# Later reads of the first pass, a reordered ACT queue, and row sums on PE in a graph layer on one Trainium2 core

## The chip, the cores and the metric

The kernel runs on one core of a Trainium2 chip. The metric is the device time of one execution in microseconds. The core's engines are PE (TensorE, matmuls), DVE (VectorE), ACT (ScalarE), POOL (GpSimd, which also issues the indirect DMAs) and SP (SyncE, which issues the other DMAs). Each engine works through its own queue of instructions in order, and the queues meet at semaphores written by hand.

## The reference, cut to what matters

```python
xn = _layernorm(x, axis=-1)                       # x: 3125 rows of 256
x = x + gnn(xn, src, dst, edge_weight) + mix(xn[None])[0]
x = x + ffn(_layernorm(x, axis=-1)[None])[0]

# gnn: support = xn @ weight; 53125 edges: out[src] += support[dst] * edge_weight; out + b
# mix: q, k, v = split(xn @ Wqkv.T); q, k = elu(.) + 1; kv = k^T v and ksum over all rows
#      (8 heads of 32); t = q kv / (q ksum + 1e-6)
#      x1 = layer_norm(t + xn) * g1 + b1; h = gelu(x1 @ W1.T + b1); y = h @ W2.T + b2
#      layer_norm(y + x1) * g2 + b2
# ffn: logits = x @ gate_w + gate_b; top 2 of 16 experts, softmax weights
#      expert_out = relu(x @ w1[e] + b1[e]) @ w2[e] + b2[e]   (256 -> 512 -> 256)
#      y = x + weighted sum of the two; (y - mean) / sqrt(var + eps) * gamma + beta
```

Everything is float32.

## The kernel before, in words

The 3125 rows make 25 tiles of 128. The work has these stages, in order.

**Sorting and messages.** The edges are sorted by target tile on the chip with one-hot matrices: `onehot` (line 901, DVE) builds two one-hot matrices for four edges' columns, `values` (line 544, ACT) scales them by weight and by edge number with eight activations, and `sort` (line 1511, PE) adds the product of each into a bank. A sorted list of 440 messages of 128 edges follows: POOL gathers 128 rows of `support` (`gather`, line 458), DVE builds a selection matrix (`select`, line 989), PE multiplies the two (`message`, line 1554), and DVE adds the result to the rows `xa` (`add` in `turn_dve`, line 1048). A turn is 16 messages; there are 27 turns and half a turn. In each engine's queue a turn is an order written out by hand: at message k come the steps whose number is k. PE's message k waits, for even k, until message k-5 has been added (turns below 20). DVE adds message k-2 at its step k and waits, for even numbers, for the message after it too. The indices of a quarter turn are copied by DVE (`indices`, line 985) after the same quarter of the turn before has been multiplied, and POOL's gathers wait for them. Turns 0 to 19 also sort 16 edge columns each, and every four turns DVE counts and places the edges of the next chunk in lumps of small instructions (`counting`, line 1133: buckets and counts in one turn, bucket starts and a scan in the next, places in the third, nothing in the fourth).

**The mixer's first pass** runs beside turns 0 to 9 for two tiles a turn (five tiles come ahead of turn 0). Per tile: PE makes k and q (`KQ`, line 1486, at message 0 and 7), ACT takes exponential and ReLU of them (`elu_parts`, line 527), DVE joins these to elu + 1 (`kq_`, line 894, at messages 2 and 9: `PASS1_AT`), PE makes v (`V_`, line 1492, messages 3 and 10), ACT copies it (`v_copy`), PE adds k^T v to its sums and transposes q (`KVQ`, line 1498, messages 8 and 14: `KV_AT`), ACT copies the transposed q (`qT_copy`, line 538), and SP stores it. V and the transposed q share a bank: `V_(t)` waits for `qT_copy(t - 1)`. ACT's queue in such a turn is `front_act` (line 575). DVE gathers the sums once in turn 10 (`kv_sums`, line 949).

**The mixer's second pass** runs one tile a turn in turns 10 to 15 (`turn_act`, line 613) and one a half turn from turn 16 on (`half_tiles`, line 317; `half_step`, line 1156, for DVE; `half_pe`, line 1676, for PE; `half_norm` and `half_gelu`, lines 623 and 631, for ACT). Per tile: PE multiplies q by the sums (`mix_t`), DVE divides, adds and takes the statistics (`start_0` to `start_5`), ACT takes the square root for this tile's first norm and the tile before's second norm in one instruction (`mix_sqrt`, line 591; the engine reloads its table between root and GELU), DVE takes the reciprocal (`rsqrt`, line 1029, event by event) and the shift (`start_6`), ACT normalises (`mix_norm`), PE transposes (`mix_x`, line 1568), ACT scales (`mix_x1T`), PE makes h (`mix_h`), ACT takes GELU, PE makes y (`mix_y`, line 1583, which waits until DVE has read the y before, `finish_2`), and DVE finishes the tile (`finish_0` to `finish_3`).

**The router** takes top two of 16 experts per row, and places all 6250 pairs of row and expert into 64 tiles of 128 slots, each of one expert. At its end DVE builds one-hot matrices in five groups (lines 1314 to 1318), PE multiplies them in 50 products (line 1723), and DVE works out the slots. The experts of the 64 tiles are multiplied early (line 1717), and copied into `etab` at line 1320, after the five groups. `slots_ready` then starts the expert loop on all engines. SP reads `etab` and loads the w2 matrices of four tiles ahead (line 430); their tile `w2s` shares its memory with the router's one-hot matrices.

**The expert loop**: POOL gathers 128 token rows (line 472), PE transposes them (`XT`, line 1727), multiplies by w1 (`HH`, line 1734) and w2 (`YY`, line 1743), DVE weighs the result, POOL scatters it to the array `y_rows` in HBM.

**The last pass**, in eight groups of 2, 4, 4, 4, 4, 3, 2 and 2 tiles (`TG`): SP loads each row's two results; DVE adds them (`add_rows`, line 1402), takes the statistics (`last_stats`), and after ACT's square root the scales (`scales`, line 1417); ACT normalises (`last_norm`, line 706); POOL multiplies by gamma in the first five groups and DVE in the others (`finish`, line 1425); POOL adds the residual (line 509), and SP stores. DVE's order, which sets the pass:

```python
for i in range(NG):
    add_rows(i)
    if i >= 1:
        scales(i - 1)
    last_stats(i)
    if i >= 2:
        finish(i - 2)
```

## Time and profile before

| | us |
|---|---|
| median of 3 runs | 1156.81 |
| lowest and highest | 1153.15, 1160.22 |
| the profiled execution's own time | 1155.44 |
| span from its first to its last instruction | 1152.6 |
| busy in the span: PE, DVE, POOL, ACT | 924.7, 837.4, 620.2, 553.3 |
| mean granted clock of PE | 0.918 |

All times within the trace are from the start of the span. The first pass lies from 149 to 401 us, the second from 421 to 782, the messages end at 803, the router runs until 847, the expert loop until 1099 and the last pass until the end. A bracket at the end of a row of the timeline says how long the engine sat idle before that instruction, and what ended the wait. "x4" counts the instructions merged into a row; a float32 product shows as two records. The granted clock is a share of 2.4 GHz: 1.00 is that level and 0.50 is 1.2 GHz, and a stretch with both shows a mean. A DMA issued by SP is not busy time of an engine. The chain of waits follows the work that ended last back to the start, and shares out the span by what it passed through.

### The profile page before, as it was taken

Reading aid. Unit: us, or ns where it says so; the run is one execution under the profiler, and the core shown is the slowest. Engines: PE = TensorE matmul, PEld = TensorE weight load, DVE = VectorE, ACT = ScalarE, POOL = GpSimd, SP = SyncE. Lnnn points to the kernel's source line nnn. Section 1 sums busy time; section 2 is a strip of 40 time slices with the busy share of each in tenths; the row PEclk is TensorE's granted clock in tenths of the full one; section 3 lists DMA queues with packets and bytes.
Section 4 is the critical chain, followed back from the end, with each engine's and each line's share of the span. In section 5 each row is a group of like instructions: output and inputs, shape, how many; then the busy total and the mean of one; then the engine's idle time right before and its main releaser. Section 6 shows DMA issues by size and latency. Waiting matters only on the chain.

```text
span 1152.6 us, 19349 instructions
## 1 busy us (share of the span) xinstructions
PE 924.7 (80%) x4772; PEld 758.9 (66%) x4772; DVE 837.4 (73%) x2709; ACT 553.3 (48%) x1536; POOL 620.2 (54%) x613
## 2 busy tenths in 40 slices
PE   0798897998889769888889987888259999999910
PEld 0587565676677558667677765657139999999900
DVE  8968368788779888998876898877924555445567
ACT  0776454464455437556666555532613333333333
POOL 0000446675666667676754777774025665665646
PEclk9999998999899899998988999989559999999955
DMA  6032222332233233333443555536536777776562
GB/s 224 18 128 71 81 69 83 96 106 87 85 103 96 79 106 109 109 94 101 133 128 121 186 183 179 166 101 95 161 105 194 214 207 208 214 218 198 182 245 102
DMA packets 97871, 155.24 MB, mean 135 GB/s; under 512 B 16099, under 2 KB 68429, under 8 KB 97666
## 3 DMA queue, kind: packets, MB, share of 16 engines
q0 software_dynamic: 27264, 74.55, 23.4%
q1 hardware_dynamic: 70530, 79.81, 20.9%
q8 instruction: 31, 0.51, 0.2%
q14 instruction: 46, 0.38, 0.1%
HBM read 129.59 MB, written 24.72 MB: 134 GB/s over the span
## 4 chain that ended last, share of the span: by engine, by line
PE 53%; DVE 24%; issue 9%; ACT 5%; DMA 4%; DVEq 4%; POOL 2%; SPq 0%; POOLq 0%; ACTq 0%
PE bank L1740 10%; PE bank L1748 9%; PE bank L1514 9%; PE bank L1559 8%; DVE xa L1060 4%; PE bank L1489 4%; DVE sel L990 3%; DMA g<-support,idxw 2%; PE bank L1483 2%; POOL g L461 1%; DVE O L905 1%; PE bank L1731 1%; PE bank L1503 1%; PE bank L1723 1%; DVE nmr L1422 1%
## 5 line engine op out<-in xcount | busy, mean ns | idle before, releaser
L461 POOL DMA_INDIRECT g<-support,idxw x440 | 443.7, 1008 | 348.9 <-DVE idxw L987 235.7
L1559 PE MATMUL bank<-g,sel 128*128 128x256 f32 x880 | 270.9, 403 | 67.4 <-DVE xa L1060 49.0
L1514 PE MATMUL bank<-OV,L 128*128 128x256 f32 x832 | 246.1, 400 | 17.5 <-ACT OV L550 11.5
L1559 PEld LDWEIGHTS bank<-g,sel 128*128 128x128 f32 x880 | 162.3, 200 | 113.5 <-issue 70.4
L1060 DVE TENSOR_TENSOR xa<-xa,bank 128x256 f32 x440 | 180.4, 410 | 25.3 <-PE bank L1559 17.4
L1514 PEld LDWEIGHTS bank<-OV,L 128*128 128x128 f32 x832 | 164.4, 200 | 48.7 <-ACT OV L550 17.7
L548 ACT ACTIVATE OV<-O,wt 128x128 f32<-128x128 f32 x416 | 161.2, 393 | 24.5 <-DVE O L905 24.5
L990 DVE TENSOR_SCALAR sel<-cs,win 128x128 f32<-128x128 f32 x440 | 149.5, 355 | 9.2 <-issue 7.3
L550 ACT ACTIVATE OV<-O,eid 128x128 f32<-128x128 f32 x384 | 150.6, 392 | 0.0
L687 ACT ACTIVATE hT<-bank,b1s 128x128 f32<-128x128 f32 x256 | 73.2, 368 | 147.2 <-PE bank L1740 147.2
L1740 PEld LDWEIGHTS bank<-x2T,w1c 128*128 128x128 f32 x1024 | 125.9, 194 | 3.2
L1740 PE MATMUL bank<-x2T,w1c 128*128 128x128 f32 x1024 | 126.2, 277 | 0.0
L1748 PE MATMUL bank<-w2s,hT 128*128 128x256 f32 x512 | 120.9, 379 | 0.0
L477 POOL DMA_INDIRECT y_rows<-yo,si x64 | 63.8, 997 | 89.6 <-DVE gi L1356 41.7
L1371 DVE SCALAR_TENSOR_TENSOR yo<-bank,ws,zo 128x256 f32<-128x256 f32 x64 | 30.9, 483 | 99.8 <-PE bank L1748 99.8
L472 POOL DMA_INDIRECT gx<-xn,gi x64 | 63.0, 984 | 69.3 <-DVE gi L1356 53.6
L1748 PEld LDWEIGHTS bank<-w2s,hT 128*128 128x128 f32 x512 | 92.4, 190 | 9.9
L905 DVE TENSOR_TENSOR L<-bank,lohi 128x512 f32<-128x512 f32 x104 | 70.6, 679 | 4.4 <-PE bank L1514 3.5
L905 DVE TENSOR_TENSOR O<-bank,lohi 128x512 f32<-128x512 f32 x104 | 70.4, 677 | 0.0
L898 DVE SCALAR_TENSOR_TENSOR kq<-Er,Rr 128x512 f32<-128x512 f32 x25 | 17.3, 691 | 53.2 <-ACT Rr L531 53.2
L541 ACT ACTIVATE qT<-bank 128x256 f32<-128x256 f32 x25 | 9.6, 384 | 93.6 <-PE bank L1505 93.6
L1376 DVE COPY w1c<-w1s 128x1024 f32 x64 | 44.2, 693 | 13.0 <-PE bank L1740 12.3
(283 smaller groups left out, 1316.5 us busy)
## 6 DMA issues: line engine op xcount, KB each, us to landing
w2s<-in_w SPq DMA_DIRECT2D x64, 512.0 KB, 4.2
w1s<-in_w SPq DMA_DIRECT2D x16, 512.0 KB, 4.2
g<-support,idxw POOLq DMA_INDIRECT x440, 2.8
mr<-mixrec SPq DMA_DIRECT2D x25, 256.0 KB
w1s<-y_rows SPq DMA_DIRECT2D x4, 1024.0 KB, 10.1
mixrec<-qT SPq DMA_DIRECT2D x25, 128.0 KB, 1.9
xn<-u SPq DMA_DIRECT2D x5, 640.0 KB, 4.2
mixrec<-xr SPq DMA_DIRECT2D x12, 256.0 KB, 2.4
```

Of the source, the lines that this page charges most:

```text
L461: pool.indirect_dma_start(out=g[:, j, :], out_offset=None, in_=support[:, :], in_offset=bass.IndirectOffsetOnAxis(ap=idxw[:, j:j + 1], axi ...
L477: pool.indirect_dma_start(out=y_d[:, :], out_offset=bass.IndirectOffsetOnAxis(ap=si[:, k:k + 1], axis=0), in_=yo[:, k, :], in_offset=None) ...
L548: last = A(OV[:, j, 0, :], O[:, j, :], ACT.Copy, scale=wt[:, i:i + 1])
L550: last = A(OV[:, j, 1, :], O[:, j, :], ACT.Copy, scale=eid[:, i:i + 1])
L687: last = A(hT[:, k % 2, c, :], B[1 + k % 2][:, c * P:(c + 1) * P], ACT.Relu, bias=b1s[:, ds(e * 4 + c, 1)])
L905: last = TTo(dst_, biota[:, 0:P].unsqueeze(1).broadcast_to([P, BW, P]), lohi[:, tab, a:a + BW].unsqueeze(2).broadcast_to([P, BW, P]), ALU. ...
L990: TS(sel[:, k, :], iota, win[:, 1, k:k + 1], win[:, 0, k:k + 1], ALU.is_equal, ALU.mult).then_inc(s["selections"], 1)
L1060: TTo(xt(b), xt(b), region(turn, k), ALU.add).then_inc(s["message_added"], 1)
L1514: mm(bsort[:, 0:2 * P], L[:, j, :], OV[:, j, :, :].rearrange("p a b -> p (a b)"), start=False, stop=False, skip_group_check=True).then_inc ...
L1559: mm(region(turn, k), sel[:, k, :], g[:, k, :], start=True, stop=True).then_inc(s["message_product"], 1)
L1740: last = mm(B[1 + k % 2][:, f * P:(f + 1) * P], w1c[:, k % 2, c * F + f * P:c * F + (f + 1) * P], x2T[:, k % 2, c * P:(c + 1) * P], start= ...
L1748: last = mm(B[5 + k % 2][:, 0:D], hT[:, k % 2, c, :], w2s[:, k, c, :], start=(c == 0), stop=(c == 3))
```

## The change

Four things change.

- **First pass**: DVE's kq steps go to messages 4 and 11, PE's KV steps to 9 and 15. On ACT the second tile's `elu_parts` goes ahead of the first tile's `qT_copy`.
- **Second pass**: in turns 10 to 15 ACT's root goes ahead of the third batch of valued edges, and normalising behind it. In the half turns ACT's order becomes root, batch, normalise, batch, x1T, GELU instead of batch, root, normalise, x1T, batch, GELU. On DVE `rsqrt`, `start_6`, `finish_2` and `finish_3` come one message later, on PE `mix_x` and `mix_h` one message later.
- **Early w2 loads**: `w2s` gets memory of its own; `etab` is copied after the first one-hot group, with a semaphore of its own, for which SP waits instead of `slots_ready`.
- **Last pass**: PE adds the two rows of each tile with two products by the identity into a PSUM bank; the statistics, ACT's normalising and DVE's multiplication by gamma, now for all groups, work on that bank, and POOL only adds the residual. The first step of DVE's loop falls away, and `scales(i - 1)` comes after `last_stats(i)`. Groups 4 to 7 use banks again and wait for the multiplication of an earlier group.

```diff
@@ -26,7 +26,8 @@
 NG = len(TG)
-GAMMA_ON_POOL = 5
+FIRST_BANK = (0, 1, 3, 5, 7, 9, 11, 12)
+BANKS_OF = {4: 0, 5: 1, 6: 2, 7: 2}
 XW = D + 2
@@ -44,7 +45,7 @@
 STATS_AT = 5
-KQ_AT, PASS1_AT, V_AT, KV_AT = (0, 7), (2, 9), (3, 10), (8, 14)
+KQ_AT, PASS1_AT, V_AT, KV_AT = (0, 7), (4, 11), (3, 10), (9, 15)
 COUNT_AT, TABLE_AT = (13, 14, 16, 17, 18, 19), 21
@@ -205,6 +206,7 @@
         b2s = sb("b2s", [P, E, D], f32)
+        w2s = sb("w2s", [P, 4, 4, D], f32)
         b1s = sb("b1s", [P, E * 4], f32)
@@ -219,25 +221,26 @@
...
-        w2s = sb("w2s", [P, 4, 4, D], f32)
...
@@ -299,6 +302,11 @@
             return u[:, ds(t * D, D)]
+
+        def summed(g_, t):
+
+            i = t - TG[g_][0]
+            return B[(FIRST_BANK[g_] + i // 2) % 8][:, i % 2 * D:(i % 2 + 1) * D]
@@ -420,7 +428,7 @@
             w2v = w2.rearrange("e (c p) h -> e p c h", p=P)
-            sp.wait_ge(s["slots_ready"], 1)
+            sp.wait_ge(s["tile_experts_known"], 1)
             eregs = [sp.alloc_register(f"sp_e{k}") for k in range(4)]
@@ -499,13 +507,7 @@
                 rows_ = u[:, a * D:b * D]
-                if i < GAMMA_ON_POOL:
-                    after(pool, "t_normed", i)
-                    by_tile = rows_.rearrange("p (t c) -> p t c", c=D)
-                    nc.gpsimd.tensor_tensor(by_tile, by_tile, vec[:, 4, :].unsqueeze(1).broadcast_to([P, b - a, D]), ALU.mult).then_inc(s["t_gamma_pool"], 1)
-                    after(pool, "t_gamma_pool", i)
-                else:
-                    after(pool, "t_times_gamma", i - GAMMA_ON_POOL)
+                after(pool, "t_times_gamma", i)
                 nc.gpsimd.tensor_tensor(rows_, rows_, xa[:, a * D:b * D], ALU.add).then_inc(s["t_finished"], 1)
@@ -578,8 +580,8 @@
                 later(turn, 2)
+                elu_parts(t + 1)
                 qT_copy(t)
-                elu_parts(t + 1)
                 later(turn, 3)
@@ -613,19 +615,27 @@
                     mix_gelu(finish)
-                for n in (1, 2, 3):
+                for n in (1, 2):
                     later(turn, n)
                 mix_sqrt(start, finish)
+                later(turn, 3)
                 mix_norm(start)
...
-            def half_norm(h):
+            def half_sqrt(h):
                 norm, _, _, finish = half_tiles(h)
...
                     mix_sqrt(norm, finish)
+
+            def half_norm(h):
+                norm = half_tiles(h)[0]
                 if h > 0 and norm is not None:
                     mix_norm(norm)
+
+            def half_x1T(h):
+                norm = half_tiles(h)[0]
+                if h > 0 and norm is not None:
                     mix_x1T(norm)
@@ -638,9 +648,11 @@
                 turn, n = HALF_TURN + h // 2, 2 * (h % 2)
+                half_sqrt(h)
                 later(turn, n + 1)
...
                 later(turn, n + 2)
+                half_x1T(h)
                 half_gelu(h)
@@ -653,7 +665,9 @@
             for h in range(2 * (TURNS - HALF_TURN) - 1, 2 * (TURNS - HALF_TURN) + 1):
+                half_sqrt(h)
                 half_norm(h)
+                half_x1T(h)
                 half_gelu(h)
@@ -709,7 +723,7 @@
                 for t in range(a, b):
-                    last = A(xu(t), xu(t), ACT.Identity, scale=rstd[:, t:t + 1], bias=nmr[:, t:t + 1])
+                    last = A(summed(i, t), summed(i, t), ACT.Identity, scale=rstd[:, t:t + 1], bias=nmr[:, t:t + 1])
                 last.then_inc(s["t_normed"], 1)
@@ -1158,13 +1172,13 @@
                 out = []
-                if at == 0 and h > 0 and (norm is not None or finish is not None):
+                if at == 1 and h > 0 and (norm is not None or finish is not None):
                     out.append(lambda: rsqrt(event))
-                if at == 1 and h > 0 and norm is not None:
+                if at == 2 and h > 0 and norm is not None:
                     out.append(lambda: start_6(norm))
-                if at == 1 and finish is not None:
+                if at == 2 and finish is not None:
                     out.append(lambda: finish_2(finish, event))
-                if at == 2 and finish is not None:
+                if at == 3 and finish is not None:
                     out.append(lambda: finish_3(finish, turn * U + n - LAG - 1))
@@ -1316,8 +1330,9 @@
                 TTo(OM[:, q, 2, :, :], OM[:, q, 0, :, :], iota_b[:, a:b].unsqueeze(1).broadcast_to([P, MT, PB]), ALU.mult).then_inc(s["r_onehot"], 1)
-            dve.wait_ge(s["r_experts_product"], 1)
-            v.tensor_copy(etab[0:1, 0:MT], B[1][0:1, 0:MT])
+                if q == 0:
+                    dve.wait_ge(s["r_experts_product"], 1)
+                    v.tensor_copy(etab[0:1, 0:MT], B[1][0:1, 0:MT]).then_inc(s["tile_experts_known"], 1)
             dve.wait_ge(s["r_sorted"], 1)
@@ -1399,16 +1414,10 @@
-            def add_rows(i):
-                a, b = TG[i]
-                dve.wait_ge(s[f"t_load{i}"], 32 if i == NG - 1 else 16)
-                rows_ = yw[:, a * 2 * D:b * 2 * D].rearrange("p (t k c) -> p t k c", k=2, c=D)
-                TTo(u[:, a * D:b * D].rearrange("p (t c) -> p t c", c=D), rows_[:, :, 0, :], rows_[:, :, 1, :], ALU.add)
-
             def last_stats(i):
-                dve.drain()
+                after(dve, "t_summed", i)
                 for t in range(*TG[i]):
-                    v.bn_stats(stats[:, 6 * t:6 * t + 6], xu(t))
+                    v.bn_stats(stats[:, 6 * t:6 * t + 6], summed(i, t))
                 dve.drain()
@@ -1424,16 +1433,17 @@
                 a, b = TG[i]
-                if i < GAMMA_ON_POOL:
-                    return
                 after(dve, "t_normed", i)
-                rows_ = u[:, a * D:b * D].rearrange("p (t c) -> p t c", c=D)
-                TTo(rows_, rows_, vec[:, 4, :].unsqueeze(1).broadcast_to([P, b - a, D]), ALU.mult).then_inc(s["t_times_gamma"], 1)
+                for t in range(a, b, 2):
+                    n = min(2, b - t)
+                    bank = B[(FIRST_BANK[i] + (t - a) // 2) % 8]
+                    last = TTo(u[:, t * D:(t + n) * D].rearrange("p (t c) -> p t c", c=D), bank[:, 0:n * D].rearrange("p (t c) -> p t c", c=D),
+                               vec[:, 4, :].unsqueeze(1).broadcast_to([P, n, D]), ALU.mult)
+                last.then_inc(s["t_times_gamma"], 1)
             for i in range(NG):
-                add_rows(i)
+                last_stats(i)
                 if i >= 1:
                     scales(i - 1)
-                last_stats(i)
                 if i >= 2:
@@ -1680,9 +1690,9 @@
                     mix_y(before)
-                if at == 3 and h > 0 and norm is not None:
+                if at == 4 and h > 0 and norm is not None:
                     mix_x(norm)
-                if at == 5 and gelu is not None:
+                if at == 6 and gelu is not None:
                     mix_h(gelu, btr[:, D:2 * D])
@@ -1767,6 +1777,18 @@
             YY(MT - 1, 3, MT // 4 - 1)
+
+            def sums(g_):
+                pe.wait_ge(s[f"t_load{g_}"], 32 if g_ == NG - 1 else 16)
+                if g_ in BANKS_OF:
+                    after(pe, "t_times_gamma", BANKS_OF[g_])
+                for t in range(*TG[g_]):
+                    n = P if t < TT - 1 else LAST
+                    for k in range(2):
+                        last = mm(summed(g_, t), ident[0:n, :], yw[0:n, (2 * t + k) * D:(2 * t + k + 1) * D], start=(k == 0), stop=(k == 1))
+                last.then_inc(s["t_summed"], 1)
+            for g_ in range(NG):
+                sums(g_)
```

## Rows read from the trace of the kernel before

**Rows 1.** The page, part 4: shares of the chain of waits by engine
```profile
PE 53%; DVE 24%; issue 9%; ACT 5%; DMA 4%; DVEq 4%; POOL 2%; SPq 0%; POOLq 0%; ACTq 0%
```

**Rows 2.** Windows: stretch, length, then busy us (instructions) of each engine, PEclk, DMA
```profile
242.80:266.50 23.70, 22.51 (x103) 17.86 (x102) 21.21 (x60) 14.96 (x49) 16.39 (x16) 1.00 0.35 105
266.50:368.90 102.40, 90.71 (x382) 71.47 (x382) 82.48 (x249) 50.99 (x161) 66.86 (x64) 0.93 0.31 93
559.80:632.60 72.80, 65.18 (x296) 53.26 (x295) 51.38 (x179) 47.77 (x121) 39.73 (x43) 0.88 0.41 130
860.00:865.00 5.00, 5.00 (x35) 4.85 (x35) 1.51 (x4) 2.69 (x10) 0.00 (x0) 0.86 0.04 13
1105.00:1110.00 5.00, 0.00 (x0) 0.00 (x0) 2.94 (x7) 1.58 (x2) 0.00 (x0) 0.50 1.00 353
```

**Rows 3.** Waits from 143 to 450 us: who waited for whom, total, times, longest
```profile
DVE kq L898 <- ACT Rr L531: 41.6, 18, 3.9
PE bank L1559 <- DVE xa L1060: 33.5, 16, 4.0
```

**Rows 4.** Timeline, first pass, DVE and PE: start, us, engine, line, operation
```profile
216.79 0.69 DVE L898 SCALAR_TENSOR_TENSOR kq<-Er,Rr 128x512 f32<-128x512 f32 x1 [2.15 <-ACT Rr L531]
...
225.74 0.67 PE L1559 MATMUL bank<-g,sel 128*128 128x256 f32 x2 [2.81 <-DVE xa L1060]
...
226.86 3.39 PE L1489 MATMUL bank<-wAs,xT 128*128 128x512 f32 x4
...
237.00 1.88 PE L1489 MATMUL bank<-wAs,xT 128*128 128x512 f32 x4
...
299.31 1.19 PE L1559 MATMUL bank<-g,sel 128*128 128x256 f32 x2 [3.36 <-DVE xa L1060]
```

**Rows 5.** Timeline of one half turn of the mixer, ACT and DVE
```profile
575.38 0.60 ACT L600 ACTIVATE xh<-mu,sm 128x256 f32<-128x256 f32 x1 [1.74 <-DVE sm L1035]
578.78 0.46 ACT L604 ACTIVATE x1T<-bank,colsb 128x128 f32<-128x128 f32 x1 [2.81 <-PE bank L1571]
...
583.23 0.63 ACT L610 ACTIVATE hTm<-bank,colsb 128x128 f32<-128x128 f32 x2
...
586.20 1.28 ACT L596 ACT_TABLE_LOAD   x1
...
587.83 0.17 DVE L1031 RECIPROCAL sm<-sm 128x2 f32<-128x2 f32 x1 [4.81 <-ACT sm L596]
```

**Rows 6.** Timeline of POOL: its last gather behind a wait, and the last
```profile
638.87 0.95 POOL L461 DMA_INDIRECT g<-support,idxw  x1 [0.78 <-DVE idxw L987]
...
793.61 0.95 POOL L461 DMA_INDIRECT g<-support,idxw  x1 [0.30 <-issue]
```

**Rows 7.** Start of the expert loop; then all gathers of L472 by line
```profile
847.84 3.41 SPq L430 DMA_DIRECT2D w2s<-in_w  x4
849.25 1.00 POOL L472 DMA_INDIRECT gx<-xn,gi  x1 [0.30 <-issue]
...
857.58 0.69 PE L1731 MATMUL bank<-cs,gx 128*128 128x128 f32 x2 [2.82 <-DMA gx<-xn,gi]
...
DMA to landing us min/median/max: 2.8/3.8/8.3
```

**Rows 8.** Timeline of the last pass, with the last products of the expert loop
```profile
1094.58 3.62 PE L1748 MATMUL bank<-w2s,hT 128*128 128x256 f32 x16
...
1105.77 0.69 DVE L1406 TENSOR_TENSOR u<-w1s 128x512 f32<-128x512 f32 x1 [7.06 <-DMA w1s<-y_rows]
...
1117.24 3.07 POOL L505 TENSOR_TENSOR u<-u,vec 128x1024 f32<-128x1024 f32 x1 [2.21 <-ACT u L712]
...
1118.28 2.05 DVE L1422 SCALAR_TENSOR_TENSOR nmr<-mv,rstd 128x4 f32<-128x4 f32 x1
...
1126.12 1.41 DVE L1411 BATCH_NORM_STATS2 stats<-u 128x6 f32<-128x256 f32 x4
...
1146.38 1.26 POOL L509 TENSOR_TENSOR u<-u,xa 128x512 f32<-128x512 f32 x1 [0.63 <-DVE u L1431]
```

More of the change, by code:

```diff
@@ L235, in gps_layer @@
         plb = sb("plb", [P, 2, PT], bf16, cr)
+        slotf = sb("slotf", [P, 4, MT], f32, cr)
+        ct = ExitStack()
+        MC = sb("MC", [P, TT, E], f32, ct)
+        IF = sb("IF", [P, 2, TT], f32, ct)
+        MM = sb("MM", [P, E, PT], bf16, ct)
+        TM = sb("TM", [P, E, PT + 1], f32, ct)
+        SM = sb("SM", [P, E, PT + 1], f32, ct)
+        VM = sb("VM", [P, E, PT], f32, ct)
+        n16 = sb("n16", [P, E], f32, ct)
+        n16i = sb("n16i", [P, E], i32, ct)
+        ct.close()
         LM = sb("LM", [P, PQ, P, PB], bf16, cr)
         OM = sb("OM", [P, PQ, 3, MT, PB], bf16, cr)
-        slotf = sb("slotf", [P, 4, MT], f32, cr)
         cr.close()
-        w2s = sb("w2s", [P, 4, 4, D], f32)
         gx = sb("gx", [P, GX, XW], f32)
@@ L275, in gps_layer @@
                  "mix_stats2 mix_added r_stats r_moments r_scales r_logits r_normed r_transposed r_rows_stored r_counts "
-                 "r_counts_copied r_behind r_tile_experts r_tile_onehot r_experts_product r_onehot r_onehot_rows r_sorted "
+                 "r_counts_copied r_behind r_tile_experts r_tile_onehot tile_experts_known r_experts_product r_onehot r_onehot_rows r_sorted "
                  "slots_ready top2_softmax token_index t_load0 t_load1 t_load2 t_load3 t_load4 t_load5 t_load6 t_load7 "
-                 "t_gamma_pool r_weights_ready row_weight weighted_bias w1_chosen t_stats t_scales t_normed t_times_gamma t_finished t_stored "
+                 "t_summed r_weights_ready row_weight weighted_bias w1_chosen t_stats t_scales t_normed t_times_gamma t_finished t_stored "
                  "beta_added held").split()
```

8 lines of the change are left out of this document (removed).

## The prediction

> **What bounds the kernel now.** I read the page's chain of waits first [rows 1]: PE has 53% of it and DVE 24%, so two engines hold the end by turns, and each stage must be asked by itself. The windows [rows 2] then give three stages in which neither is full. Next come the table of waits and the timelines.
>
> In the **first pass** (turns 0 to 9) one period of four turns takes 102.4 us at a granted clock of 0.93 [rows 2]. DVE waits for the exponentials and ReLUs of ACT before its kq product, 41.6 us in 18 waits, and PE waits for DVE's additions, 33.5 us in 16 [rows 3]. These are one story: DVE, in order, stands at kq for 2.15 us (216.79); its additions come late by that; PE, which may run only six messages ahead, stands for 2.81 us (225.74); and the next KQ product then runs at the lower clock, 3.39 us for what takes 1.88 later on [rows 4].
>
> In the **mixer** the half turns from 559.8 to 632.6 us, five of them, take 72.8 us, 14.6 each, with PE busy 13.0, DVE 10.3 and ACT 9.6 of it [rows 2]. The loop that sets this runs through ACT's queue: square root, shift on DVE, normalise, transpose on PE, x1T, four valued edges, GELU, four more, and only then the next root, for which DVE stands 4.81 us [rows 5].
>
> From 638.87 us **POOL** no longer waits: its gathers follow each other every 1.25 us until 793.61 [rows 6]. What is won before 638 us therefore moves the whole rest forward, and what the mixer's later turns might win is worth nothing.
>
> Before the **expert loop** PE stands for the second gathered tile until 857.58, though its gather was issued at 849.25; four w2 loads of 512 KB went out at 847.84 and shared the DMA engines with it. The fastest gather of that line lands in 2.8 us, the median one in 3.8 [rows 7].
>
> In the **last pass** DVE is the bound from 1105.77, and POOL's multiplication blocks it: the 4-element scale instruction at 1118.28 takes 2.05 us and ends at 1120.33, when POOL's multiplication of 1117.24 ends (1120.31) [rows 8].
>
> **Part 1, first pass.** kq moves from DVE's messages 2 and 9 to 4 and 11, the KV products from PE's 8 and 14 to 9 and 15, and ACT takes the second tile's exponentials ahead of qT. No instruction is added. PE's KQ(t+1) at message 7 is then read four messages later, and no longer behind the copy that needs the KV product. So the wait of the second kq goes whole, but add(8) asks for message 9 there, so some 1 us of the wait returns; the first kq's wait gives way to add(0)'s wait for message 1, which also stands behind KQ, and shrinks by half a microsecond. For the turn around 216.79: 2.15 + 0.5 us earlier, less 0.6 for the kq instruction, which now comes ahead of more additions: 2.1 us, against PE's wait of 2.81. With the wait gone the low clock goes as well: 3.39 less 1.88 for KQ, and 0.4 for the two products before it, 1.9 us. That makes 4.0 us, twice. Three waits like that of 299.31 (3.36 us, behind DVE's scan at message 11) have a second kq ahead of them in the same way, with waits of up to the 3.9 of [rows 3]; I take 2.5 + 1.9 = 4.4 each. Three of about 4 us stand behind the bucket starts at message 2, and kq had little to do with them: 1 us each. Sum 8.0 + 13.2 + 3 = **24**. Turns without counting are PE's already (22.5 of 23.7 us at clock 1.00 [rows 2]) and give nothing. The bounds: below, the second kq alone and no clock, 8; above, PE at its own 85 us per period (102.4 less its waits, some 11, and three low-clock stretches of 2), 34 over ten turns. In turn 10 the KV sums wait for a product one message later: under 1 us, inside the sum.
>
> New waits: V(t+1) on PE now stands behind qT(t), which is queued behind two ACT instructions. KQ(t+1) ends two messages and sorts earlier than the KV product, 1.7 us, and the two take some 1.2 us (each reads twice the columns of the 0.6 us at 575.38 [rows 5], and a start is half of it), so they are done; if not, V holds the messages behind it, 1 us a turn. The third batch of valued edges follows qT: sort 12 comes two messages later. Nothing.
>
> **Part 2, mixer.** In turns 10 to 15 the root goes ahead of the third batch. No DVE wait stands there, so nothing is won; the batch starts 1.6 us after the root, before PE's sort 12. In the half turns the new loop is, from [rows 5]: four valued edges 2.4 us (over them the 1.74 us until the shift), normalise 0.6, then 2.8 until the transpose plus one message and sort, 0.9 (over them four valued edges), x1T 0.8, until the first GELU product ends 1.8 (the table load within), GELU 0.6, load and root 1.6: 11.5 us. Before it was 14.2 to 15.6. DVE alone has 10.3. But PE's mix_y stands at message 3 as before, while the DVE instruction that it waits for comes one message later, which costs up to 0.9: I take 12.3. Five half turns: 72.8 − 61.5 = **11**. Bounds: 2 (the loop stays PE's) and 18 (11.0 each).
>
> **Part 3, early w2.** Copying the tile experts moves from behind the fifth one-hot group to behind the first: 0.2 us on DVE, while PE has ten products queued. SP's wait ends some 15 us earlier; behind it in SP's queue stands only this loop, and it is moved past nothing on POOL's. The four loads, 2 MB, are through before 847 even at the 353 GB/s of [rows 2], 6 us. The second gather then lands at 849.25 + 2.8 to 3.8: PE starts at 852.1 to 853.1 instead of 857.58. The loop after is PE's back to back, so this shift is kept: **5** (bounds 2 and 5.5). w2s in its own memory costs nothing.
>
> **Part 4, last pass.** Removed: DVE's additions (0.69 us for two tiles) and POOL's multiplications, about 2.3 us for four tiles unblocked. Added: on PE two products of 128x256 per tile; 16 records take 3.62 us [rows 8], two records a product, so 0.87 us a tile at the high clock, 3.5 a group of four, twice that at the low one; on DVE the multiplication of all tiles, the size of the additions. The stretch at 1105 has the low clock (0.50), the expert loop's start rose to 0.86 within 860 to 865 of uninterrupted products [rows 2]. Group 0 thus takes 3.5 us instead of 0.69; a group's 1 MB lands in 3 us, so PE then runs on, warm from about 1109.7: sums end at 1109.2, 1112.9, 1116.4, 1119.8, 1123.3. DVE takes per group 1.8 (statistics, 1.41 of it the first step [rows 8]), 0.5 (two small ones), 1.3 (two multiplications of 0.69): 3.6 us, plus 0.3 behind POOL's remaining addition, so statistics of group 4 start at 1123.5, of group 7 at 1135.2, the last multiplication ends at 1142.7 and POOL at 1144.0, where now the last addition ends at 1147.64: **3.6 less**. Bounds: 6 (PE no limit) and 8 slower (PE cold throughout: 25 tiles at 1.73 us).
>
> The scale instruction has two inputs in SBUF and was blocked; for a multiplication with one input in PSUM no row of before shows either answer, and if it were blocked the last one would cost 0.8 us more. The Trainium skill (SBUF — State Buffer, Who interferes with whom) says that a DVE instruction with at most one SBUF input, outside its two-port modes, does not contend with GpSimd. By that rule the last pass gives 3.6 us, without it 2.8.
>
> **The sum.** 24 + 11 + 5 + 3.5 = 43.5 from the profiled execution's own 1155.4 us (span 1152.6): 1112. That execution is 1.4 us under the median of the runs, 1156.8.
>
> **Rivals.** (a) DVE's counting lumps, not kq, hold the first pass: DVE's busy 82.5 of 102.4 us has drains between. Then part 1 gives 8: 1128. For: PE's waits come right behind lumps. Against: PE stood at 225.74 for little more than DVE had stood at 216.79, and the turns without a lump show no such wait. Chance 0.17. (b) The mixer's loop stays: the transpose comes a message later and x1T behind four valued edges, which it was ahead of. Part 2 gives 2: 1121. 0.13. (c) The last pass's PE stays at the low clock, +8 instead of −3.6: 1124. 0.07; against it, 860 to 865. (d) Slower: PE's remaining waits, shorter but more frequent, keep the low clock through the first pass. PE has 20.4 us of products a turn (32 of messages and sorts at 0.43, two KQ of 1.72, some 3.2 for the rest); at a mean clock of 0.72 that is 28.3 against 25.6 now, +27 over ten turns, less the other parts' 19.5: 1163. It decides from a clock of 0.74 down. Against: a wait of 2.81 precedes each drop now, and turns without such waits read 1.00. 0.03. (e) PE reaches its own floor: part 1 gives 34, part 2 14: 1099. 0.10. (f) The KV, order and root moves do nothing, as the waits move to the next instruction: parts 3 and 4 only, 1147. 0.02.
>
> **How the numbers follow.** The forecast has 0.48, with 1103 to 1120 as its own range. Leaving out (d), (f) and the outermost of (a) and (e), the range is 1098 to 1130. A measurement of this kernel tells some 0.5% (6 us) from no change; all cases but (d) are faster by more: faster 0.95, within 0.02, slower 0.03.
>
> **What would show it.** Part 1: DVE's waits at kq near 10 us instead of 41.6, PE's under 15, four turns in 92 to 94 us, clock 0.97. Part 2: roots' reciprocals 12.3 us apart, DVE's wait for them under 1 us each. Part 3: w2 loads at about 832, the gap between the second gather's issue and its transpose under 4 us. Part 4: scale instructions under 0.6 us on most groups, clock 1.0 from 1110 of now on. Wrong if four turns still take over 98 us, or POOL waits for indices after turn 19.

## The result, and the profile after

The changed kernel takes **1097.3 us** (median of 4 runs, 1095.03 to 1099.67) against 1155.35 of the kernel before beside it (4 runs): ratio 0.949, 95% interval 0.945 to 0.953. The prediction said 1112, range 1098 to 1130: the sign and all four places were right, the size was 14.7 us short, and the median lies 0.7 us below the range. The profiled execution took 1098.05 us, span 1096.2, mean granted clock 0.949 (0.918 before), so the span is 56.4 us shorter.

Where that went is best read by stage. The marks are DVE's copies of the message window (one per turn), its first copy of a token index, its last expert result, and the end of POOL's last addition. All columns but the first two are experiments of the next section.

| stage, us | before | changed | part 1 alone | part 2 alone | part 3 alone | part 4 alone |
|---|---|---|---|---|---|---|
| window copies 1 to 11 | 270.0 | 239.7 | 239.9 | 270.0 | 270.3 | 272.8 |
| 11 to 17 | 144.5 | 143.5 | 144.0 | 144.9 | 144.4 | 144.4 |
| 17 to 21 (turns 16 to 19) | 102.6 | 84.9 | 102.8 | 84.8 | 102.4 | 102.4 |
| 21 to first token index | 204.3 | 204.0 | 201.4 | 202.0 | 202.9 | 204.2 |
| to the last expert result | 251.4 | 248.0 | 250.9 | 251.5 | 246.5 | 251.6 |
| to POOL's last end | 49.4 | 45.6 | 49.4 | 49.5 | 49.4 | 45.0 |

Windows of the changed kernel (stretch, length, busy us of PE, PEld, DVE, ACT, POOL, then granted clock, DMA share, GB/s): a period of four turns, the same split by turn, five half turns, and the last pass's start.

```profile
252.60:275.90 23.30, 21.15 (x88) 16.30 (x87) 20.96 (x85) 11.70 (x38) 14.14 (x15) 0.93 0.33 97
275.90:298.10 22.20, 21.14 (x97) 17.02 (x96) 21.00 (x52) 13.29 (x41) 17.29 (x15) 1.00 0.35 102
298.10:318.30 20.20, 19.46 (x88) 15.61 (x88) 18.75 (x58) 11.84 (x39) 15.06 (x16) 1.00 0.38 112
318.30:342.30 24.00, 24.00 (x115) 19.92 (x115) 21.32 (x60) 14.73 (x45) 18.40 (x19) 1.00 0.39 115
252.60:342.30 89.70, 85.76 (x384) 68.85 (x383) 82.03 (x250) 51.56 (x161) 64.89 (x64) 0.98 0.36 106
528.80:582.50 53.70, 53.70 (x284) 45.62 (x283) 50.00 (x178) 45.79 (x116) 38.07 (x40) 1.00 0.54 169
1055.00:1060.00 5.00, 5.00 (x15) 4.03 (x14) 1.01 (x4) 1.58 (x2) 0.00 (x0) 0.58 1.03 364
1060.00:1065.00 5.00, 5.00 (x25) 4.41 (x24) 2.02 (x10) 1.18 (x3) 0.00 (x0) 1.00 1.04 389
```

Set beside [rows 2]: the period of 102.4 us at a clock of 0.93 is 89.7 at 0.98, and in its one turn without counting (318.3) PE is busy from end to end. The five half turns of 72.8 us are 53.7, and PE is busy in all of them, at 1.00: there the engine itself is the limit. The waits of the first pass (143 to 410 us), beside [rows 3]:

```profile
PE bank L1569 <- DVE xa L1074: 13.9, 10, 2.5
DVE kq L912 <- ACT Rr L533: 3.9, 1, 3.9
```

41.6 us of kq waits are one of 3.9, which lies ahead of the turns. PE's 33.5 are 13.9. Three of the ten stand behind the bucket starts, 5.6 us together (11.4 before); the longest, 2.5, stands behind the scan of turn 1. The first row below is the wait behind the bucket starts of turn 5, and the clock falls behind it. The second is the same wait in another execution of the same program (e18 below), and there it doesn't; the windows show both:

```profile
269.80 0.67 PE L1569 MATMUL bank<-g,sel 128*128 128x256 f32 x2 [2.15 <-DVE xa L1074]
270.35 0.67 PE L1569 MATMUL bank<-g,sel 128*128 128x256 f32 x2 [2.14 <-DVE xa L1074]
```

```profile
269.00:275.00 6.00, 5.20 (x12) 3.28 (x13) 6.00 (x18) 0.00 (x0) 1.21 (x2) 0.72 0.07 22
269.00:275.00 6.00, 4.66 (x18) 3.39 (x19) 6.00 (x18) 1.16 (x3) 1.34 (x2) 1.00 0.12 38
```

The turn takes 23.3 us in both.

In the mixer, the timeline of ACT from one root to the next, with DVE's reciprocals and PE's transpose, beside [rows 5]:

```profile
571.61 0.30 ACT L598 ACTIVATE sm<-sm,cs 128x2 f32<-128x2 f32 x1
...
571.94 0.17 DVE L1045 RECIPROCAL sm<-sm 128x2 f32<-128x2 f32 x1 [0.21 <-ACT sm L598]
...
574.15 0.58 ACT L602 ACTIVATE xh<-mu,sm 128x256 f32<-128x256 f32 x1
...
576.69 0.39 ACT L552 ACTIVATE OV<-O,eid 128x128 f32<-128x128 f32 x1
577.24 0.38 PE L1581 MATMUL bank<-cs,xh 128*128 128x128 f32 x2
577.66 0.46 ACT L606 ACTIVATE x1T<-bank,colsb 128x128 f32<-128x128 f32 x1 [0.58 <-PE bank L1581]
...
580.27 0.63 ACT L612 ACTIVATE hTm<-bank,colsb 128x128 f32<-128x128 f32 x2 [0.51 <-PE bank L1590]
580.92 1.28 ACT L598 ACT_TABLE_LOAD   x1
582.21 0.30 ACT L598 ACTIVATE sm<-sm,cs 128x2 f32<-128x2 f32 x1
...
582.54 0.17 DVE L1045 RECIPROCAL sm<-sm 128x2 f32<-128x2 f32 x1 [0.33 <-ACT sm L598]
```

Root to root is 10.6 us. The 4.81 us for which DVE stood at the root are 0.2 to 0.3. Eight valued edges now lie between root and x1T, and ACT still waits 0.58 there for PE, so they don't hold it up.

The start of the expert loop, beside [rows 7]: the w2 loads are issued 14.6 us ahead of the first token index (at 797.66) instead of 1.0 behind it, and from the second gather's issue to its transpose it is 3.9 us, where it was 8.3.

```profile
783.02 2.54 SPq L438 DMA_DIRECT2D w2s<-in_w  x4
...
800.03 1.00 POOL L480 DMA_INDIRECT gx<-xn,gi  x1 [0.30 <-issue]
...
803.93 0.69 PE L1741 MATMUL bank<-cs,gx 128*128 128x128 f32 x2 [1.18 <-DMA gx<-xn,gi]
```

The last pass, beside [rows 8]:

```profile
1057.01 0.76 DVE L1420 BATCH_NORM_STATS2 stats<-bank 128x6 f32<-128x256 f32 x2 [10.84 <-PE bank L1788]
...
1061.62 1.43 DVE L1420 BATCH_NORM_STATS2 stats<-bank 128x6 f32<-128x256 f32 x4 [3.52 <-PE bank L1788]
...
1074.00 0.35 DVE L1431 SCALAR_TENSOR_TENSOR nmr<-mv,rstd 128x4 f32<-128x4 f32 x1
...
1086.26 1.80 POOL L511 TENSOR_TENSOR u<-u,xa 128x768 f32<-128x768 f32 x1 [1.03 <-DVE u L1440]
1086.77 1.31 DVE L1431 SCALAR_TENSOR_TENSOR nmr<-mv,rstd 128x2 f32<-128x2 f32 x1
...
1088.76 2.48 POOL L511 TENSOR_TENSOR u<-u,xa 128x512 f32<-128x512 f32 x2 [0.70 <-DVE u L1440]
1089.15 0.69 DVE L1440 TENSOR_TENSOR u<-bank,vec 128x512 f32<-128x512 f32 x1 [0.46 <-ACT bank L726]
```

The sums of the first two groups run largely at the low clock, and the second group's statistics start 4.6 us behind the first's (e12 below asks which of the two, clock or rows, holds them). At the end, the scale instruction of 1086.77 (two inputs in SBUF) ends at 1088.08, with POOL's addition (1088.06); the multiplication of 1089.15 (one input in PSUM) runs through POOL's next addition in its usual 0.69.

### The profile page after: what moved, and what is told of

Read it like the earlier page. It is cut to its first block, busy times and chain, and to the rows that moved or that the text cites. A ratio compares the mean times of both kernels' runs of the same rounds, so it can differ in the third digit from the quotient of the medians.

```text
span 1096.2 us, 19542 instructions
## 1 busy us (share of the span) xinstructions
PE 931.8 (85%) x4872; PEld 767.4 (70%) x4872; DVE 826.3 (75%) x2711; ACT 552.3 (50%) x1536; POOL 600.6 (55%) x608
## 4 chain that ended last, share of the span: by engine, by line
PE 54%; DVE 23%; issue 9%; DMA 5%; DVEq 4%; POOL 3%; ACT 1%; SPq 0%; POOLq 0%
PE bank L1750 11%; PE bank L1758 10%; PE bank L1524 10%; PE bank L1569 8%; DVE xa L1074 4%; DVE sel L1004 3%; PE bank L1499 3%; POOL g L469 2%; DMA g<-support,idxw 2%; PE bank L1493 2%; PE bank L1788 2%; DVE O L919 2%; PE bank L1741 1%; DMA mr<-mixrec 1%; DVE L L919 1%
## 5 line engine op out<-in xcount | busy, mean ns | idle before, releaser
L469 POOL DMA_INDIRECT g<-support,idxw x440 | 438.6, 997 | 303.9 <-DVE idxw L1001 183.2
L1569 PE MATMUL bank<-g,sel 128*128 128x256 f32 x880 | 266.5, 394 | 45.3 <-DVE xa L1074 28.5
L1524 PE MATMUL bank<-OV,L 128*128 128x256 f32 x832 | 242.2, 394 | 19.9 <-ACT OV L552 13.8
L1569 PEld LDWEIGHTS bank<-g,sel 128*128 128x128 f32 x880 | 158.4, 194 | 89.6 <-issue 46.3
L1524 PEld LDWEIGHTS bank<-OV,L 128*128 128x128 f32 x832 | 159.7, 196 | 52.0 <-ACT OV L552 23.1
L1391 DVE COPY w1c<-w1s 128x1024 f32 x64 | 44.3, 693 | 8.6 <-PE bank L1750 8.0
L532 ACT ACTIVATE Er<-bank 128x512 f32<-128x512 f32 x25 | 14.9, 597 | 66.5 <-PE bank L1499 66.5
L1499 PE MATMUL bank<-wAs,xT 128*128 128x512 f32 x100 | 48.0, 602 | 0.0
```

The lines of the kernel that those rows point to most:

```text
L469: pool.indirect_dma_start(out=g[:, j, :], out_offset=None, in_=support[:, :], in_offset=bass.IndirectOffsetOnAxis(ap=idxw[:, j:j + 1], axi ...
L1499: last = mm(bkq[:, :], xT[:, t * D + k * P:t * D + (k + 1) * P], wAs[:, k, 0:2 * D], start=(k == 0), stop=(k == 1))
L1524: mm(bsort[:, 0:2 * P], L[:, j, :], OV[:, j, :, :].rearrange("p a b -> p (a b)"), start=False, stop=False, skip_group_check=True).then_inc ...
L1569: mm(region(turn, k), sel[:, k, :], g[:, k, :], start=True, stop=True).then_inc(s["message_product"], 1)
```

## Experiments

**Each part alone**, on the kernel before. Of the diff: part 1 is the line of message numbers and `elu_parts(t + 1)` ahead of `qT_copy(t)`; part 2 the edits of `turn_act`, `half_*`, `half_step` and `half_pe`; part 3 those of `w2s`, its memory and `tile_experts_known`; part 4 the rest.

> The kernel before with part 1 alone: the kq reads at messages 4 and 11, the KV products at 9 and 15, and ACT's exponentials of the second tile ahead of qT. Theory (the parts are independent, each is worth what its stage won with the whole change): the copies of the window at turn 10 come 30 to 31 us earlier than 421.0, every later stage is as long as before, total 1125 (ratio 0.973). Rival (the recorded working of part 1, 24 us, with the other 7 us owed to another part of the change): 1131 (0.979).

> The kernel before with part 2 alone: root ahead of the edges, shift, finish_2 and finish_3 a message later on DVE, mix_x and mix_h a message later on PE, x1T behind the edges on ACT. Theory (independent, and PE's own floor is the length of a half turn): five half turns take 54 us instead of 72.8, total 17 to 18 us less, 1138 (0.985). Rival 1 (the recorded working: the loop is still a loop through ACT, and a message is lost at mix_y): five half turns 61.5, total 1144 (0.990). Rival 2 (POOL, whose gathers follow each other from turn 20, is met earlier when the first pass hasn't been shortened, or starts from a fuller backlog): the half turns gain but the end gains under 10 us, 1146 or more.

> The kernel before with part 3 alone: w2s in memory of its own, the tile experts copied behind the first one-hot group, w2 loads on their own semaphore. Theory: the first w2 loads are issued some 15 us ahead of where they were, the second gather's transpose starts under 4 us behind the gather's issue, and the end comes 3.3 to 4.4 us earlier (ratio 0.996 to 0.997); some 1 us of the 4.4 goes back at the expert loop's start, where PE starts before its clock has risen. Rival (the loads delay the record stores or index loads ahead of the router's end): the end moves by under 1.5 us.

> The kernel before with part 4 alone: rows summed on PE, statistics read from PSUM, gamma on DVE out of PSUM, POOL only adds. Theory: from the last expert result to POOL's last end 45.6 us instead of 49.4, end 3.9 us earlier (ratio 0.9966). Rival (the gain of the last pass with the whole change hung on what came before it, as the clock or the arrival of rows): within 1 us of no change or slower.

Measured: 1122.5, 1135.8, 1150.9 and 1150.6 us; ratios 0.974 (0.971 to 0.978), 0.984 (0.980 to 0.987), 0.997 (0.994 to 0.999) and 0.996 (0.994 to 0.998). Each interval excludes no change, though parts 3 and 4 give 3 to 4 us, where single runs of the kernel before lie between 1147 and 1158. The four savings add to 4.9% of the kernel before, the whole change has 5.1%. In the table each part shortens its own stage by what the whole change shortens it, within 1.5 us, and no other stage changes by more than 3 us, as the stage behind copy 21 and the first pass do from run to run. So the parts are independent within that spread, the rivals fall, and the missing 13 us are in the sizes of parts 1 and 2.

**Part 1, its two halves.**

```
e5:  PASS1_AT, KV_AT = (4, 11), (9, 15)            # ACT as before
e6:  elu_parts(t + 1) ahead of qT_copy(t)          # message numbers as before
```

> Half of part 1 on the kernel before: only the message numbers (kq reads at 4 and 11, KV products at 9 and 15); ACT still takes qT of the first tile ahead of the second tile's exponentials. Theory (the reads' place in DVE's queue is what counts, ACT had the exponentials ready two messages later in either order): four turns take about 90 us as with part 1 whole, end 1123 to 1126. Rival (the exponentials are held behind qT, which waits for a KV product that now itself comes a message later, so the second kq still waits): four turns 95 us or more, 1135 or more.

> The other half of part 1 on the kernel before: only ACT's order (the second tile's exponentials ahead of the first tile's qT); kq reads stay at messages 2 and 9. Theory: the second kq's wait (1.9 us in a turn) goes, the first one's at message 2 stays, so about a third of the gain: 1143 to 1147. Rival (one of the two waits of a turn is enough to keep PE's lead used up at each counting lump): within 3 us of the kernel before, as the low-clock stretches stay.

Measured: 1130.5 us (0.978, 0.972 to 0.984) and 1136.7 (0.983, 0.977 to 0.990). Copies 1 to 11 take 240.9 and 251.0 us, against 239.7 with both: 29.1 and 19.0 us less than before. Each half alone takes most of the 30.3, for both shorten the same wait. (The profiled run of e5, 1125.4 us, is the fastest of its five. By the medians the halves give 26 and 20 us, and e5 lies between its theory, 1126 at most, and its rival, 1135 or more.) The kq waits of 143 to 430 us are 7.7 and 21.0 us (41.6 before), PE's for DVE 19.4 and 22.9. e6 gave twice what was expected: I had counted only the second kq's wait. In e6 turns 16 to 19 took 107.7 us instead of 102.6, for which I have no reason.

**Part 1, waits against clock.** PE is given products of zeros, added into the sort bank, just where it would stand.

```
 for k in range(U if turn < TURNS else LASTU):
+    for _n in range(FILL.get((turn, k), 0)):
+        mm(bsort[:, 0:2 * P], zeros[:, 0:P], zeros[:, 0:2 * P], start=False, stop=False, ...)
     message(turn, k)
e14: FILL = {(0, 12): 3, (1, 6): 7, (5, 6): 8, (9, 6): 8, (1, 14): 7, (5, 14): 7, (9, 14): 7, (3, 0): 6, (7, 0): 6}
e13: FILL = {(1, 6): 3, (5, 6): 4, (9, 6): 4}
```

> The kernel before with 59 products of zeros where PE stands in the first pass (3 to 8 at each of nine waits of 1.4 to 4.0 us). No wait of DVE or ACT is changed by it. It prices the clock alone. Theory (the clock is a third to a half of part 1's 30.7 us): nine low-clock stretches are gone, the window of turn 10 is copied 10 to 14 us earlier than 421.0, end 1141 to 1145 (ratio 0.988 to 0.991). Rival (PE's low clock is hidden, as DVE's waits for the exponentials hold the turn): within 3 us of the kernel before.

> The changed kernel with 3, 4 and 4 products of zeros ahead of message 6 in turns 1, 5 and 9, where PE stands 1.6, 2.2 and 1.9 us behind the bucket starts. Theory (a standing PE is what brings the low clock; the stretch of some 3.6 us at 0.5 behind the wait costs 1.9 us): those stretches are gone, turn 5 is some 2 us shorter, turn 10's window is copied at 385 to 387 instead of 390.3, end 3 to 5 us earlier if PE holds the end there, 1092 to 1094. Rival (DVE, busy 21 of 23 us there, holds the turn, PE only catches up later in it): under 1 us.

e14, the kernel before with 59 products more and nothing else: **1141.6 us**, ratio 0.989 (0.986 to 0.992); up to the 12th window copy 281.3 us instead of 295.5. First its window over four turns, then, in the kernel before, the three stretches of such a period at the lower clock, all of them gone in e14:

```profile
262.70:359.00 96.30, 93.61 (x424) 75.51 (x424) 82.42 (x250) 50.99 (x161) 67.23 (x64) 1.00 0.33 99
```

```profile
284.20:288.20 4.00, 4.00 (x10) 2.68 (x9) 4.00 (x12) 0.00 (x0) 0.95 (x1) 0.57 0.00 0
298.50:305.00 6.50, 5.69 (x18) 4.91 (x19) 5.75 (x19) 0.38 (x1) 4.97 (x6) 0.50 0.31 92
328.50:332.50 4.00, 4.00 (x8) 2.05 (x7) 3.77 (x11) 0.00 (x0) 2.85 (x3) 0.57 0.20 66
```

So filling PE's waits, with the low clock gone, is worth 14.2 us, beside part 1's 30.7, and 6.1 beside 12.7 in a period of four turns. The rest, 16.5 and 6.6 us, would be the waits, if the two add. They don't part cleanly. DVE's waits at kq from 143 to 450 us are 41.6 us in [rows 3] and in e14

```profile
DVE kq L898 <- ACT Rr L531: 33.8, 15, 3.9
```

though no step of DVE or ACT was moved: the kq waits behind 226.86 and its like, where KQ ran at the low clock, are shorter or gone. Some of those waits were the clock's doing. e13 is 1095.2 us (0.948, 0.945 to 0.951); up to the 12th copy it takes 263.8 us, the changed kernel 264.7 in its first profile and 263.7 in e18, without any fill. So the fills give nothing that can be told from no change. The clock of turn 5 is now 1.00 and the turn takes 23.2 us, where the changed kernel has 23.3 at 0.93 and e18 23.3 at 1.00: DVE, busy 21 of it, holds it there. The theory that paid 14 us in the kernel before falls in the changed one; its rival is right.

**Part 2, its two halves.** e7 is the kernel before with ACT's queue of the half turns alone (root ahead of four edges, x1T behind the next four), e8 with the moved messages of DVE and PE alone.

> Part of part 2 on the kernel before: in the half turns ACT's queue alone (root ahead of the four edges, x1T behind the next four); DVE and PE keep their messages. Theory (the loop root, shift, normalise, transpose, x1T, GELU, root decides): the root no longer stands behind four edges, but x1T does, and PE's transpose is where it was, so about half: five half turns 62 to 66 us, total 1142 to 1147. Rival (PE, whose mix_x and mix_h stand at their old messages, now waits for x1T and holds its own sorts and messages): nothing won or slower, 1153 or more.

> The rest of part 2 on the kernel before: in the half turns the DVE steps and PE's mix_x and mix_h a message later, ACT's order as before. Theory (same loop): a message more of slack at the root (1.3 us of its 4.8 us wait) and at the transpose, the loop through ACT stays as long: five half turns 68 to 73 us, total 1150 to 1155. Rival (the places alone do it, ACT's order is free): five half turns 58 us or less, total under 1142.

e7: 1139.1 us (0.986, 0.979 to 0.993), turns 16 to 19 84.7 us, the whole of part 2's gain (84.8 in e2), where I had expected about half. e8: 1166.3 us (**1.010**, 1.006 to 1.013), slower than theory and rival had it (its profiled run, 1159.6, is the fastest of ten); turns 16 to 19 112.1 us, 9.6 more than before. The waits of e8 from 540 to 625 us:

```profile
ACT x1T L604 <- PE bank L1571: 20.5, 5, 6.1
DVE sm L1031 <- ACT sm L596: 16.2, 5, 5.1
PE bank L1587 <- DVE y L1039: 10.2, 4, 2.8
```

ACT's whole queue stands at x1T for a transpose that PE now makes a message later, the four edges and the root behind it come later, and PE at mix_y stands 2.6 us each time for finish_2. The moved messages cost time unless ACT's order is changed; with it they are worth nothing, as e7 and, in the whole change, e10 show.

**The charge at mix_y, and what the moved messages are worth.** e9: in the changed kernel finish_2 and finish_3 at messages 3 and 4 of a half turn instead of 2 and 3. e10: the changed kernel without the edits in `turn_act`, `half_step` and `half_pe`.

> On the changed kernel: in the half turns finish_2 and finish_3 one DVE message later again (3 and 4), PE's mix_y stays at message 3. It sizes the charge of 0.9 us per half turn that the prediction put on mix_y standing ahead of what it waits for. Theory (PE fills the half turn by itself, at 10.7 us; mix_y now starts some 0.6 us behind finish_2's end, and that slack is all there is): PE waits under 1 us a half turn, five of them take 54 to 58 us, end 1098 to 1103. Rival (the loop DVE to PE sets the half turn, so that a message of 1.3 us comes back whole each time): five half turns 60 us, end 1107 or more.

> The changed kernel without the edits that runs so far show to be worth nothing: turns 10 to 15 keep the root behind the third batch, DVE and PE keep their old messages in the half turns; ACT's order in them is the changed one. Theory (ACT's order is all of part 2; the root's place in turns 10 to 15 has no wait behind it): as the changed kernel, 1095 to 1100. Rival (in the shorter program the old messages collide): 1103 or more.

e10: 1097.0 us (0.952, 0.948 to 0.955), as the changed kernel. e9: **1115.8 us** (0.967, 0.963 to 0.970), 18.5 more. But five half turns from 540.3 take 54.5 us, as the theory had it; the time goes from 636 us on, in the half turns that have no sorts left. There PE has less to do (98.2 of 121.9 us busy, clock 0.79), nothing covers the wait at mix_y, and POOL's gathers, the bound until then, start waiting for indices. The wait of e9 from 615 to 760 us:

```profile
PE bank L1597 <- DVE y L1053: 27.2, 12, 3.2
```

The changed kernel has 2.2 us in two waits there, and its stage is 204.0 us long, e9's 223.2: 1.6 us for each of twelve half turns. Theory and rival were each right in one kind of half turn, and I had not asked about the second kind.

**Part 4, inputs in SBUF.** ACT writes its normalised rows to `u` instead of back to the bank, and DVE's multiplication reads `u`.

> The changed kernel, but in the last pass ACT writes its normalised rows to SBUF and DVE's gamma multiplication reads both its inputs there, beside POOL's additions. Same instructions, same sizes. Theory (an instruction of DVE with both inputs in SBUF is blocked while POOL adds, one with an input in PSUM isn't): some gamma multiplications take as long as the POOL addition beside them, the last one, 0.69 us before, over 1.5, the last pass 1 to 5 us longer. Rival (POOL blocks by writing, whatever DVE's inputs are): the last pass within 0.5 us of 45.6.

1096.2 us (0.951, 0.948 to 0.954), last pass 45.9 us against 45.6 in the changed kernel and 45.3 in e10 and e18. Only one multiplication meets an addition of POOL, and it takes 1.40 instead of 0.69 us:

```profile
1085.32 1.26 POOL L511 TENSOR_TENSOR u<-u,xa 128x512 f32<-128x512 f32 x1 [0.70 <-DVE u L1440]
1085.73 1.40 DVE L1440 TENSOR_TENSOR u<-u,vec 128x512 f32<-128x512 f32 x1 [0.49 <-ACT u L726]
```

It ends 0.55 us behind the end of POOL's addition (1086.58), so it ran mostly behind it. The theory is right in the instruction and wrong in the size, as the other groups' multiplications lie between POOL's additions anyway. The 0.8 us that the prediction put on a blocked last multiplication is 0.7 here. The Trainium skill (SBUF — State Buffer, Who interferes with whom) says that a DVE instruction with at most one input in SBUF, outside its two-port modes, does not contend with GpSimd. The trace of the changed kernel agrees: 0.69 us with one such input beside POOL's addition; with two it was 1.40.

**The low clock outside the first pass.** 15 products of identity by gamma's rows into the bank used latest, on PE ahead of the last pass's sums (e12), together with e13's fills (e15), and with 12 more ahead of PE's wait for the slots and 3 between its first two transposes (e16); e17 has these two without the fills and without the edits that e10 drops; e18 is the changed kernel again.

> The changed kernel with 15 products of no use (identity by gamma's rows, into the bank that the last pass takes latest) on PE between the last expert product and the first sum, where PE stands 7.5 us. They price the low clock of the first two groups: sums of group 1 end 4.6 us behind those of group 0 at a clock of 0.58. Theory (with PE at work until the first rows land, the clock stays at 1.00, group 0 takes 1.8 us instead of 3.8, group 1 3.5): the statistics of group 1 start about 3 us earlier, PE then leads DVE, the end comes 2 to 3 us earlier (1094.5 to 1095.5). Rival (the next landings of rows hold the sums, not the clock): under 0.7 us.

> The fills of turns 1, 5 and 9 and the 15 products ahead of the last pass together. Theory (they are apart in time, so they add): what the fills alone give, and 2.6 to 3.2 us more, some 1090. Rival (what PE wins in the first pass meets POOL's gathers after turn 20 and stays there): 1094, as with the last pass's alone.

> As before it, and 12 products of no use ahead of PE's wait for the slots and 3 between its first two transposes of gathered tiles, at the expert loop's start, where the clock is 0.50 until 810. Theory (the first two hidden products at the low clock, 3.6 and 2.8 us instead of 1.95 each, put off the whole loop behind them, which PE runs back to back): 1.5 to 2.5 us more off the end than with the fills and the last pass alone, some 1088. Rival (the next gathers and the ReLUs hold the second step): under 0.5 us, or later, if the products run at the low clock and are still going when the first tile lands.

> Part 1, ACT's order in the half turns, parts 3 and 4, without the moved messages of the half turns and the root's move in turns 10 to 15, without fills in the first pass, with the products of no use ahead of the last pass and at the expert loop's start. Theory (fills in the first pass and the dropped edits were worth nothing): 4 to 6 us under the changed kernel of the same call, near 1092. Rival (the fills or the moved messages did carry some of it): within 2 us of the changed kernel.

> The changed kernel again, beside the one with fewest edits and on the same chip. Both theories: ratio 0.949 within its interval, 1096 to 1098.

| | us | ratio, interval | token index to last result | last result to POOL's end |
|---|---|---|---|---|
| e12 | 1094.6 | 0.949, 0.947 to 0.952 | 247.6 | 44.3 |
| e15 | 1094.9 | 0.948, 0.946 to 0.950 | 246.7 | 44.2 |
| e16 | 1092.7 | 0.946, 0.943 to 0.948 | 244.8 | 44.1 |
| e17 | 1095.3 | 0.947, 0.942 to 0.951 | 244.9 | 44.1 |
| e18 | 1095.6 | 0.948, 0.943 to 0.953 | 247.2 | 45.3 |

In e12 the clock is 1.00 until PE's last sum, but the last pass is 44.3 us, against 44.8 to 45.6 in four runs without these products (e10, e13, e18 and the changed kernel), so it gains 0.5 to 1.3 us, not 3: the second group's sums, no longer slow, now wait for their rows, and its statistics start 4.9 us behind the first's, no earlier behind them than at the low clock. Theory and rival each have a part. The timeline of e12, PE:

```profile
1051.51 1.99 PE L1788 MATMUL bank<-w1s,cs 128*128 128x256 f32 x8 [1.33 <-DMA w1s<-y_rows]
1054.68 7.61 PE L1788 MATMUL bank<-w1s,cs 128*128 128x256 f32 x34 [1.17 <-DMA w1s<-y_rows]
```

From the first token index to the last result e16 and e17 take 244.8 and 244.9 us, the runs without the products at its start 246.2 (e13) to 248.0, so they gain 1.3 us or more. In the time of the whole kernel e17 beside e18 is 0.3 us; the stage behind copy 21 was 2.2 us longer in its profiled run. The theories of e15 and e17 (1090, and 4 to 6 us under the changed kernel) missed, and their rivals' numbers came. e16 is 2.2 us under e15, as its theory had it, but not the 1088 that was built on 1090. No version is shown to be faster than the changed kernel.

## Why the prediction came out short

**What bounds the kernel, and where the change acts:** right. POOL takes over after turn 19 (204.3 and 204.0 us), turns 10 to 15 give nothing (0.5 us for turn 10's lump, 0.5 for the rest), the four parts add.

**Part 1, 24 predicted, 30.7 measured.** The mechanism held: kq's waits were the cause of PE's, and rival (a), that the lumps held it and part 1 would give 8, is refuted by e1, e5 and e6 (the lumps hold turn 5 only once the kq waits are gone, by e13). The step that failed is the price of the low clock: "1.9 us" at each of five places, 9.5 us, where e14 gave 14.2, with the share of the kq waits that goes with the clock. Of the three low-clock stretches in a period it priced two, and the one behind 299.31 like the one behind 225.74, though it lasts 6.5 us against some 4. The waits themselves were sized at 14.5 against a rest of 16.5. The "1 us each" at three bucket starts, with which kq was said to have little to do, was too little, as these waits fell from 11.4 to 5.6 us together; the "2.5" each behind the scan was too much, 10.4 to 4.6 in the changed kernel's first profile and 7.1 in e18. "92 to 94 us" for four turns is 89.7.

**Part 2, 11 predicted, 17.6 measured.** Two steps failed. The first is "until the transpose plus one message and sort, 0.9 (over them four valued edges)": the prediction put 2.8 and then 0.9 between the end of the normalisation and x1T, the trace has 2.9 in all (574.73 to 577.66), so root to root is 10.6, not 11.5. ACT waits for PE in it, and PE is full, so how short the loop alone could be isn't shown. The second is the charge of "up to 0.9" at mix_y, hence 12.3 and "12.3 us apart": it is nil, as PE is busy for every microsecond of these half turns and holds them at 10.7 by itself; e9, with one message more, keeps 10.9. The charge exists, 1.6 us a half turn, but one message later and only where no sorts are left. The prediction treated the moved messages as part of the gain; by e7 and e10 ACT's order is all of it.

**Part 3, 5 predicted, 4.4 measured** at the transpose (and 3.3 to 4.8 by the last expert result, in the changed kernel and in e3). **Part 4, 3.6 predicted, 3.9 measured**, in part by luck, for two of its steps missed. The sums were expected warm 4 us behind the first, and the clock was 0.58 over 1055 to 1060 still, the first sum being at 1053.19. "Under 0.6 us on most groups" missed: the eight scale instructions take 0.16, 0.17, 0.16, 0.35, 0.93, 1.20, 1.32 and 1.31, since DVE reaches them at an ever earlier point of POOL's addition. Four of the eight lie over 0.6.

**The rivals.** (b), (c), (d) and (f) are refuted: the mixer gave 17.6, not 2; the last pass is not cold; PE's clock rose from 0.918 to 0.949; and e1 and e2 show parts 1 and 2 at work. (e), PE at its own floor, 1099, came nearest: in the mixer PE is full, and 17.6 us is more than the 14 that (e) took and close to the bound of 18; in the first pass 30.7 lies between my sum and its 34, as PE is busy 85.8 of 89.7 us. That its total fits within 2 us is luck in part, as these two errors cancel. Its 34 is also two periods of 17 us, where ten turns hold two and a half, so by its own working PE's floor lies lower. It had 0.10, because in both stages I took the loop that I could add up for the bound; both gains came out too small, and that they err on the same side is why the range missed.

## What to carry to other kernels

Price a wait of PE with the low clock behind it, for as long as the trace shows that lasting: here filling the waits gave 14.2 us, where the first pass won 30.7. It pays only where PE is the bound: where DVE was, filling gave nothing. When a loop through several engines comes out within a microsecond of one engine's busy time, take that engine's busy time for the forecast. Cut a part of a change into its queue orders and its moved positions before believing that both are needed; and when a step is moved later, look at every stage that runs the same code, for the one with the least cover decides.

## What was not expected of the hardware

Work of no use made a kernel faster: 59 products of zeros, 27 us of PE busy time put where it stood, took 1.1% off the kernel before, for the granted clock stayed at 1.00 instead of falling to 0.50 (1.2 GHz) behind eight waits of 2.8 to 4.0 us. The same trick in the changed kernel, with turn 5 at 1.00 instead of 0.93, gave nothing in the first pass, as DVE was the bound there. And the clock behind the same wait isn't always the same: a wait of 2.1 us was followed by the low clock in one execution of the changed kernel and not in another. How much of the first pass runs at the low clock differs likewise between kernels that run the same instructions until then: up to the 11th window copy the kernel before took 270.0 us, at a mean clock of 0.95, e4 272.8 at 0.94, and e7 and e8 267.4 and 267.2 at 0.96.
